# One projection moved to the end of the previous iteration, and a result tile with one buffer instead of two, in a fused two-layer transformer kernel

## Chip, cores and metric

The kernel runs on one core of one Trainium2 chip. Times are microseconds (us) on the device, from the first to the last instruction of that core and the little that lies around them.

## What is computed

Two layers over x of shape (16, 256, 128), all in float32. The change touches only the first, a self-attention with 16 heads of 8 channels, inside a residual with layer norms:

```python
def _L0_attn_ref(x, w_qkv, b_qkv, w_o, b_o):        # b=16, l=256, d=128, h=16, c=8
    qkv = jnp.einsum('bld,ed->ble', x, w_qkv) + b_qkv
    q, k, v = jnp.split(qkv, 3, axis=-1)            # each reshaped to (b, l, h, c)
    attn = jax.nn.softmax(jnp.einsum('blhc,bmhc->bhlm', q, k) * SCALE, axis=-1)
    heads = jnp.einsum('bhlm,bmhc->blhc', attn, v).reshape(b, l, d)
    return jnp.einsum('bld,ed->ble', heads, w_o) + b_o + x

x = x + _layernorm(_L0_attn_ref(_layernorm(x), ...))
x = x + _layernorm(_L0_ffn_ref(_layernorm(x), ...))   # attention over 4 heads, then a mixture of 8 experts
```

## The kernel before

The program is three blocks, one after the other: `first_layer` (to about 332 us), the second attention with the sorting of tokens, and the experts. Each engine has its own hand-written list of instructions, in order, and the engines meet at counting semaphores. Nothing reorders the lists.

**The pipeline of the first layer.** An iteration `i` of TensorE works on three batches at once. It computes the scores of batch i+1 a first time, only for the maximum of each row (`scores_for_max`, line 209, into the three banks of `psA`, head by head); it computes the scores of batch i, transposed and with the maximum subtracted (`scores`, line 226, into the three banks of `psB`); and it multiplies the exponentials by the values, four heads at a time (`attend`, line 240, into `psO`). VectorE takes the row maxima out of `psA` (`maxima`, line 331), ScalarE takes the exponentials out of `psB` (line 493). An iteration is cut into eight groups, g = 0 to 7. Each group has two heads of `scores_for_max` and two of `scores`; the groups 1, 3, 5 and 7 end in an `attend`. A head's `scores_for_max` may only start once `maxima` has emptied the bank of three heads before (semaphore `a_free`), and the same holds for `scores` and the exponentials (`b_free`).

**The small steps.** All other matmuls of the layer share one PSUM bank, `misc`, and take it in turns: `turns` is a list of the users in order, `begin(name)` on TensorE waits until every earlier user has been read out (semaphore `free`), and the engine that reads a result out counts `free` up. The users are, for each batch: `xT` (the transposed normalised input, read out by ScalarE), `q` and `k` (two matmuls each, read out by ScalarE), `v` (`prep_v`, two matmuls at line 191, read out by ScalarE in `values_in`), and `out` (`project`, the output projection, also line 191, read out by VectorE in `residual`, line 317, which adds the input and writes `r1`). `residual(i-1)` is the last thing that VectorE does in its iteration i, behind the maxima of heads 14 and 15 of batch i+1 (those of group 7) and `turn_maxima` (line 339).

**After the residual.** `residual_stats` (lines 302 and 305) follows in VectorE's next iteration, behind the first two maxima; then GpSimd's `add_attention` normalises `r1` and adds it to x, and counts `x1_ok`. GpSimd also makes `km` (`spread`, line 586, once per iteration), and, in four iterations only, prepares a bias for the experts with long operations (`bias_part`, line 617, and `bias_sum`, line 626).

Of the kernel before, what the change touches and what calls it, by code (L numbers as in the profile page):

```python
# [12 lines left out]
P = 128  # L13
# [13 lines left out]
def count(value):  # L27

    return max(value, 0) if isinstance(value, int) else value

def first_layer(nc, x, w_qkv, b_qkv, w_o, b_o, ident, identh, minus_half, xs, out, kept, loads2, loaded2, w, loads,
                loaded):

    with ExitStack() as ctx:
        def sb(name, shape, dt=F32):
            return ctx.enter_context(nc.sbuf_tensor(name, shape, dt))

        def pb(name, shape, dt=F32):
            return ctx.enter_context(nc.psum_tensor(name, shape, dt))  # L40

        def sem(name):
            return ctx.enter_context(nc.semaphore(name))
# [17 lines left out]
        mv_r = sb("mv_r", [P, 2, 2])  # L61
        nm = [sb(f"nm{k}", [P, 2]) for k in range(2)]
        ve = [sb(f"ve{k}", [P, 2]) for k in range(2)]
        rs = [sb(f"rs{k}", [P, 2]) for k in range(2)]
        xnT = sb("xnT", [P, 2, L1])
        q = sb("q", [P, SLOTS, 2, L1])
# [9 lines left out]
        on = sb("on", [P, 8, 4, C1])  # L76
        onR = sb("onR", [P, L1])
        onT = sb("onT", [P, L1])
        r1 = sb("r1", [P, 2, 2, P])
        nr = sb("nr", [P, 2, P])  # L80

        psA = pb("psA", [P, 3, 512])
# [2 lines left out]
        misc = pb("misc", [P, 512])  # L85
# [6 lines left out]
        S = {n: sem(n) for n in names}  # L92
# [4 lines left out]
        def fits(i, d):  # L97

            return 0 <= i + d <= LAST
# [6 lines left out]
        def turn(*name):  # L106

            turns[name] = len(turns)
# [4 lines left out]
            for what in ("xT", "q", "k", "v"):  # L113
                turn(what, b)
        for i in range(LAST + 2):
            for what, b in (("v", i), ("xT", i + 2), ("q", i + 2), ("k", i + 2), ("out", i - 1)):
                if 0 <= b <= LAST and (what, b) not in turns:
                    turn(what, b)

# [28 lines left out]
        def _(pe):  # L148
            T = nc.tensor

            def begin(*name):

                pe.wait_ge(S["free"], turns[name])
# [5 lines left out]
            for k in range(4):  # L159
                last = T.transpose(misc[:, k * P:(k + 1) * P], w_nat[:, k, :], ident[:, :])  # L160
# [4 lines left out]
            for k in range(2):  # L165
                for t in range(2):
                    last = T.matmul(misc[:, 2 * k + t:2 * k + t + 1], brow[0:1, k, t, :], one[:, :],
                                    start=True, stop=True)
            last = T.matmul(misc[:, 4:5], bv_row[0:1, :], one[:, :], start=True, stop=True)
# [18 lines left out]
            def token_major(lhs, k):  # L188

                for c in range(2):  # L190
                    last = T.matmul(misc[:, c * P:(c + 1) * P], lhs[:, c * P:(c + 1) * P], wvo[:, k, :],
                                    start=True, stop=True)
                last.then_inc(S["full"], 1)

            def prep_v(b):
                begin("v", b)
                token_major(xnT[:, b % 2, :], 0)

            def scores_for_max(b, n):

                h = n ^ 2
                if n == 0:
                    pe.wait_ge(S["q_ok"], 4 * b + 4)
                    pe.wait_ge(S["k_ok"], 2 * b + 2)
                    pe.wait_ge(S["km_ok"], b + 1)
                pe.wait_ge(S["a_free"], count(16 * b + n - 2))
                depth = 24 if h < 12 else C1
                for c in range(2):
                    last = T.matmul(psA[:, (16 * b + n) % 3, c * L1:(c + 1) * L1],  # L209
                                    query_part(b, h, depth, c),  # L210
                                    keys(b, h, depth, slice(0, L1)), start=True, stop=True)
                last.then_inc(S["a_full"], 1)

            def scores(b, h):

                if h % HALF == 0:
                    pe.wait_ge(S[f"mrow{h // HALF}"], 16 * HALF * (b + 1))
                if b < LAST or h < 3:
                    pe.wait_ge(S["b_free"], count(16 * b + h - 2))
                elif h < 5:  # L220
                    pe.wait_ge(S["a_free"], 16 * B1)
                else:
                    pe.wait_ge(S["b_free"], 16 * b + h - 4)
                depth = 26 if h < HALF else 27
                for c in range(2):
                    last = T.matmul(bank_of(b, h)[:, c * L1:(c + 1) * L1],  # L226
                                    keys(b, h, depth, slice(c * P, (c + 1) * P)), queries(b, h, depth, slice(0, L1)),
                                    start=True, stop=True)
                last.then_inc(S["b_full"], 1)

            def attend(b, quad):

                pe.wait_ge(S["b_free"], 16 * b + 4 * quad + 4)
                if quad == 0:
                    pe.wait_ge(S["v_ok"], b + 1)
                if quad % 2 == 0:
                    pe.wait_ge(S["o_ev"], 2 * b + quad // 2)
                for c in range(2):
                    for j in range(4):
                        last = T.matmul(psO[32 * j:32 * j + 32, (quad % 2) * L1:(quad % 2 + 1) * L1],  # L240
                                        v32[:, b % SLOTS, c, 4 * quad + j, :], pr[:, (4 * quad + j) % PRING, c, :],
                                        start=(c == 0), stop=(c == 1))
                last.then_inc(S["av_done"], 1)

            def project(b):
                pe.wait_ge(S["onT_ok"], b + 1)
                begin("out", b)
                token_major(onT, 1)

            def iteration(i):  # L250
                here, next_, done = fits(i, 0), fits(i, 1), fits(i, -1)
                for g in range(8):
                    if next_:
                        scores_for_max(i + 1, 2 * g)
                        scores_for_max(i + 1, 2 * g + 1)
                    if here and next_:
                        scores(i, 2 * g)
                        scores(i, 2 * g + 1)
                    if here and not next_ and g % 2 == 0:
                        for h in range(2 * g, 2 * g + 4):  # L260
                            scores(i, h)
                    if here and g in (3, 5, 7):
                        attend(i, g // 2 - 1)
                    if g == 0 and i >= 2 and here:
                        prep_v(i)
                    if g == 1 and done:
                        attend(i - 1, 3)
                    if g == 1 and fits(i, 2):
                        prep_x(i + 2)
                    if g in (2, 4) and fits(i, 2):  # L270
                        prep_qk(i + 2, g // 2 - 1, 0)
                        prep_qk(i + 2, g // 2 - 1, 1)
                    if g == 6 and done:
                        project(i - 1)

            pe.wait_ge(S["w_ok"], 5)
            prep_x(0)
# [18 lines left out]
        def _(dve):  # L296
            V = nc.vector

            def ln_stats(kind, b, src, dst):

                for c in range(2):
                    V.bn_stats(st[kind][:, c, :], src[:, c, :]).then_inc(S[f"stats{kind}"], 1)
                for c in range(2):
                    dve.wait_ge(S[f"stats{kind}"], 2 * b + c + 1)
                    last = V.bn_aggr(dst[:, c, :], st[kind][:, c, :])
                last.then_inc(S[f"aggr{kind}"], 1)
# [6 lines left out]
            def residual(b):  # L313
                dve.wait_ge(S["full"], turns[("out", b)] + 1)
                dve.wait_ge(S["xnb_ok"], b + 1)
                dve.wait_ge(S["x1_ok"], count(b - 1))
                V.tensor_tensor(out=r1[:, b % 2, :, :], in0=misc[:, 0:2 * P].rearrange("p (c d) -> p c d", c=2),
                                in1=xnb_all[:, 2 * b:2 * b + 2, :], op=ALU.add).then_inc(S["free"], 1)

            def residual_stats(b):  # L320
                dve.wait_ge(S["free"], turns[("out", b)] + 1)
                dve.wait_ge(S["x1_ok"], b)
                ln_stats(1, b, r1[:, b % 2, :, :], mv_r)

            def maxima(b, n):
                h = n ^ 2
# [213 lines left out]
        def _(pool):  # L540
            G = nc.gpsimd
# [48 lines left out]
            def add_attention(b):  # L590

                ln_scale(1, b, mv_r)
                for c in range(2):
                    last = G.tensor_scalar(nr[:, c, :], r1[:, b % 2, c, :], nm[1][:, c:c + 1], rs[1][:, c:c + 1],
                                           ALU.add, ALU.mult)
                last.then_inc(S["ln1_step"], 1)
                pool.wait_ge(S["ln1_step"], 4 * b + 4)
                G.tensor_tensor(x_all[:, 2 * b:2 * b + 2, :], nr[:, :, :], x_all[:, 2 * b:2 * b + 2, :],
                                ALU.add).then_inc(S["x1_ok"], 1)
# [1080 lines left out]
```

## Time and profile before

| | us |
|---|---|
| median of 3 runs | 649.26 (647.69 to 652.44) |
| the profiled execution, its own time | 649.26 |
| its span, first to last instruction | 647.5 |
| TensorE busy, of the span | 530.5 (82%) |
| VectorE busy | 454.8 (70%) |
| ScalarE busy | 373.4 (58%) |
| GpSimd busy | 327.1 (51%) |

The profiled execution's own time is its span and 1.76 us around it. The shares are means over three blocks with different limits; the change lies in the first block alone, so the rows below are of that block.

Tiles appear without the numbers of their buffers, and names that end in a digit lose it: `r` is `r1`, `v` is `v32`, `psA`, `psB` and `psO` are as in the code.

### The profile page before, as it was taken

To read this page: it belongs to the slowest core of one execution; us is meant where nothing else is said; L and a number is where in the kernel's file an instruction comes from. 1 tells how busy PE (TensorE), PEld (TensorE's weight loads), DVE (VectorE), ACT (ScalarE), POOL (GpSimd) and SP (SyncE) were. 2 spreads that over 40 slices of the span, in tenths; PEclk is the share of its full clock that TensorE was granted. 3 is DMA by queue.
4 is the path that set the end of the run, shared out by engine and by line. 5 is a ranking of instruction groups with operands and counts; after the bars stand their busy time and mean duration, and the time that the engine had idled before them with its cause. 6 is when DMAs were issued, how large, how long until landed. Compare 5 with 4: busy or idle time off the path is not lost. (4 is left out here: it accounts for less than half of the span.)

```text
span 647.5 us, 16117 instructions
## 1 busy us (share of the span) xinstructions
PE 530.5 (82%) x5228; PEld 398.6 (62%) x5228; DVE 454.8 (70%) x1285; ACT 373.4 (58%) x989; POOL 327.1 (51%) x543
## 2 busy tenths in 40 slices
PE   2899999999999999999917888887766229999920
PEld 2576666666665566666506777776655229999920
DVE  2265789888888888888534888886786605788870
ACT  1215676676676576676604988866772015677750
POOL 5141134444456555421245367767888710377776
PEclk9999999999999999999956999979995559999975
DMA  4200523110000010010110000000000222234333
GB/s 107 72 2 2 164 68 53 23 23 17 19 15 9 18 20 19 19 19 19 36 32 32 2 1 2 2 3 9 17 23 29 73 60 67 45 49 63 35 33 33
DMA packets 38100, 21.63 MB, mean 33 GB/s; under 512 B 13433, under 2 KB 36353, under 8 KB 38018
## 3 DMA queue, kind: packets, MB, share of 16 engines
q1 hardware_dynamic: 18544, 10.65, 7.2%
q0 software_dynamic: 6640, 4.92, 5.4%
q10 hardware_dynamic: 12834, 5.04, 3.1%
q8 instruction: 43, 0.70, 0.5%
q14 instruction: 39, 0.32, 0.2%
HBM read 10.11 MB, written 8.12 MB: 28 GB/s over the span
## 5 line engine op out<-in xcount | busy, mean ns | idle before, releaser
L331 DVE TENSOR_REDUCE nmax<-psA 128x2 f32<-128x512 f32 x256 | 164.9, 686 | 62.3 <-PE psA L209 61.7
L493 ACT ACTIVATE pr<-psB 128x512 f32<-128x512 f32 x250 | 136.0, 595 | 93.7 <-PE psB L226 93.6
L209 PE MATMUL psA<-km,qp 24*128 24x256 f32 x768 | 127.9, 429 | 2.2 <-DVE nmax L331 1.7
L226 PE MATMUL psB<-q,km 26*128 26x256 f32 (+1 forms) x752 | 111.6, 413 | 0.4 <-DMA q<-mT 0.4
L209 PEld LDWEIGHTS psA<-km,qp 24*128 24x128 f32 x768 | 80.9, 199 | 34.7 <-DVE nmax L331 23.2
L1602 POOL DMA_INDIRECT out<-wz,ys x39 | 63.5, 1628 | 54.4 <-ACT wz L1557 45.6
L586 POOL TENSOR_TENSOR km<-kraw,rows_of 128x768 f32<-128x768 f32 x16 | 23.5, 1468 | 120.6 <-ACT kraw L468 113.0
L226 PEld LDWEIGHTS psB<-q,km 26*128 26x128 f32 (+1 forms) x752 | 69.7, 190 | 1.5 <-DMA q<-mT 0.8
L240 PE MATMUL psO<-pr,v 128*32 128x256 f32 x1024 | 69.3, 389 | 0.1
L1165 ACT ACTIVATE prob<-psS,nbias 128x128 f32<-128x128 f32 x128 | 45.6, 381 | 12.5 <-DVE nbias L984 12.4
L1458 DVE TENSOR_TENSOR hT<-psH,e_nb1T 128x512 f32<-128x512 f32 x39 | 27.0, 692 | 31.7 <-PE psH L1419 23.8
L240 PEld LDWEIGHTS psO<-pr,v 128*32 128x32 f32 x1024 | 26.9, 110 | 32.6 <-issue 21.0
L891 PE MATMUL psS<-kT,qT 128*128 128x128 f32 x256 | 44.9, 304 | 0.0
L183 PE MATMUL misc<-xnT,wqk 128*128 128x256 f32 x128 | 40.5, 444 | 3.3 <-ACT xnT L442 1.9
L1419 PE MATMUL psH<-yT,own 128*128 128x128 f32 x312 | 42.9, 282 | 0.0
L209 PE MATMUL psA<-kraw,qp 8*128 8x256 f32 x256 | 42.7, 416 | 0.0
L1433 PE MATMUL psO<-e_w,hT 128*128 x312 | 41.2, 275 | 0.0
L1540 ACT ACTIVATE own<-e_w 128x512 f32 x39 | 24.3, 622 | 28.1 <-PEq L752 23.0
L891 PEld LDWEIGHTS psS<-kT,qT 128*128 128x128 f32 x256 | 39.2, 193 | 1.6
L1419 PEld LDWEIGHTS psH<-yT,own 128*128 128x128 f32 x312 | 39.7, 199 | 0.0
L1433 PEld LDWEIGHTS psO<-e_w,hT 128*128 128x128 f32 x312 | 38.0, 192 | 0.0
L1269 POOL DMA_INDIRECT y_sorted<-y_all,slot_i x32 | 33.5, 1046 | 8.6 <-issue 8.3
(198 smaller groups left out, 1173.6 us busy)
## 6 DMA issues: line engine op xcount, KB each, us to landing
q<-mT SPq DMA_DIRECT2D x256, 1.0 KB
ys<-y_sorted SPq DMA_DIRECT2D x39, 72.0 KB, 1.9
e_w<-W ACTq DMA_DIRECT2D x1, 2048.0 KB
e_w<-W ACTq DMA_DIRECT2D x4, 512.0 KB
xs<-x_all SPq DMA_DIRECT2D x16, 128.0 KB
out<-x_all SPq DMA_DIRECT2D x15, 128.0 KB, 3.7
x_all<-x SPq DMA_DIRECT2D x1, 1536.0 KB, 9.0
out<-wz,ys POOLq DMA_INDIRECT x39
```

Of the source, the lines that this page charges most:

```text
L183: made = T.matmul(misc[:, t * L1:(t + 1) * L1], wqk[:, k, t, :], xnT[:, b % 2, :], start=True, stop=True)
L209: last = T.matmul(psA[:, (16 * b + n) % 3, c * L1:(c + 1) * L1], query_part(b, h, depth, c), keys(b, h, depth, slice(0, L1)), start=True, ...
L226: last = T.matmul(bank_of(b, h)[:, c * L1:(c + 1) * L1], keys(b, h, depth, slice(c * P, (c + 1) * P)), queries(b, h, depth, slice(0, L1)), ...
L240: last = T.matmul(psO[32 * j:32 * j + 32, (quad % 2) * L1:(quad % 2 + 1) * L1], v32[:, b % SLOTS, c, 4 * quad + j, :], pr[:, (4 * quad + j ...
L331: V.tensor_reduce(nmax[:, b % 2, hf, :, at], psA[:, (16 * b + n) % 3, :].rearrange("p (c m) -> p c m", c=2), AX.X, ALU.max, negate=True).t ...
L493: A.activation(pr[:, h % PRING, :, :].rearrange("p c l -> p (c l)"), bank_of(b, h), ACT.Exp, scale=SCALE1).then_inc(S["b_free"], 1)
L891: last = T.matmul(at, qT2[:, n, h, c * P:(c + 1) * P], kT2[:, n, c * P:(c + 1) * P], start=False, stop=True)
L1165: A.activation(prob[:, n, c, h, :], psS[c][:, h * P:(h + 1) * P], ACT.Exp, bias=nbias[:, c, h:h + 1], scale=SCALE2, accum_out=den[:, n, c, ...
L1269: G.indirect_dma_start(y_sorted, bass.IndirectOffsetOnAxis(slot_i[:, j:j + 1], 0), y_all[:, j, :], None).then_inc(sent, 16)
L1419: last = T.matmul(psH[t % 2][:, f * P:(f + 1) * P], own[:, t % 3, f * P:(f + 1) * P], yT[:, t % 3, :], start=True, stop=True)
L1433: last = T.matmul(to, hT[:, t % 2, f, :], w["w2"][:, f, bass.ds(e, P)], start=False, stop=(f == NF - 1))
L1602: G.indirect_dma_start(out, bass.IndirectOffsetOnAxis(ids[:, t % RING, P:P + 1], 0), wz[:, t % WRING, :], None, compute_op=ALU.add).then_i ...
```

## The change

It does two things. The turn of `v` for batch i+1 is taken at the end of iteration i instead of near the start of iteration i+1: in `turns` it stands behind `out(i-1)`, and TensorE computes it in group 7, behind that group's scores and `attend`, in iterations 1 to 14. What reads it (`values_in`, in ScalarE's group 0 of iteration i+1) stays where it was. And `r1` has one buffer instead of two, so `residual(b)` itself waits until GpSimd has finished with the residual of batch b-1 (`x1_ok` at b, where it was b-1), and `residual_stats` needs no wait for that any more.

```diff
-        r1 = sb("r1", [P, 2, 2, P])
+        r1 = sb("r1", [P, 2, P])
...
-            for what, b in (("v", i), ("xT", i + 2), ("q", i + 2), ("k", i + 2), ("out", i - 1)):
+            for what, b in (("xT", i + 2), ("q", i + 2), ("k", i + 2), ("out", i - 1), ("v", i + 1)):
...
-                    if g == 0 and i >= 2 and here:
-                        prep_v(i)
                     if g == 1 and done:
                         attend(i - 1, 3)
...
                     if g == 6 and done:
                         project(i - 1)
+                    if g == 7 and i >= 1 and next_:
+                        prep_v(i + 1)
...
-                dve.wait_ge(S["x1_ok"], count(b - 1))
-                V.tensor_tensor(out=r1[:, b % 2, :, :], in0=misc[:, 0:2 * P].rearrange("p (c d) -> p c d", c=2),
+                dve.wait_ge(S["x1_ok"], b)
+                V.tensor_tensor(out=r1[:, :, :], in0=misc[:, 0:2 * P].rearrange("p (c d) -> p c d", c=2),
                                 in1=xnb_all[:, 2 * b:2 * b + 2, :], op=ALU.add).then_inc(S["free"], 1)
...
                 dve.wait_ge(S["free"], turns[("out", b)] + 1)
-                dve.wait_ge(S["x1_ok"], b)
-                ln_stats(1, b, r1[:, b % 2, :, :], mv_r)
+                ln_stats(1, b, r1, mv_r)
```

On TensorE, the end of one iteration and the start of the next stand in the kernel before as follows. The first row is the output projection of group 6 (`onT`), the next three are group 7, then come group 0 with the `v` projection (`xnT`) behind it, and group 1.

```order
184 L191 MATMUL misc<-wvo,onT 128x128 x2
185 L209 MATMUL psA<-kraw,qp 128x256 x4
186 L226 MATMUL psB<-q,kraw 128x256 x4
187 L240 MATMUL psO<-pr,v32 32x256 x8
188 L209 MATMUL psA<-km,qp 128x256 x4
189 L226 MATMUL psB<-q,km 128x256 x4
190 L191 MATMUL misc<-wvo,xnT 128x128 x2
191 L209 MATMUL psA<-km,qp 128x256 x4
192 L226 MATMUL psB<-q,km 128x256 x4
193 L240 MATMUL psO<-pr,v32 32x256 x8
```

In the changed kernel the same place on TensorE reads:

```order
184 L191 MATMUL misc<-wvo,onT 128x128 x2
185 L209 MATMUL psA<-kraw,qp 128x256 x4
186 L226 MATMUL psB<-q,kraw 128x256 x4
187 L240 MATMUL psO<-pr,v32 32x256 x8
188 L191 MATMUL misc<-wvo,xnT 128x128 x2
189 L209 MATMUL psA<-km,qp 128x256 x4
190 L226 MATMUL psB<-q,km 128x256 x4
191 L209 MATMUL psA<-km,qp 128x256 x4
192 L226 MATMUL psB<-q,km 128x256 x4
193 L240 MATMUL psO<-pr,v32 32x256 x8
```

The `v` projection has moved ahead of both scores of group 0, directly behind the `attend` of group 7, and the scores of groups 0 and 1 now follow each other with nothing between. VectorE's list has the same instructions in the same order as before.

## Rows read from the trace of the kernel before

**Rows 1.** Busy time of each engine, steady iteration: sum, then granted clock, DMA share, GB/s.
```profile
135.00:152.00 17.00, 16.98 (x216) 10.73 (x214) 14.67 (x35) 11.91 (x26) 7.05 (x14) 1.00 0.11 22
```

**Rows 2.** Timeline (start, length): the `km` of successive iterations, one an iteration.
```profile
130.98 1.47 POOL L586 TENSOR_TENSOR km<-kraw,rows_of 128x768 f32<-128x768 f32 x1 [5.68 <-ACT kraw L468]
147.91 1.47 POOL L586 TENSOR_TENSOR km<-kraw,rows_of 128x768 f32<-128x768 f32 x1 [5.68 <-ACT kraw L468]
...
198.71 1.47 POOL L586 TENSOR_TENSOR km<-kraw,rows_of 128x768 f32<-128x768 f32 x1 [5.68 <-ACT kraw L468]
218.75 1.47 POOL L586 TENSOR_TENSOR km<-kraw,rows_of 128x768 f32<-128x768 f32 x1 [7.41 <-ACT kraw L468]
237.16 1.47 POOL L586 TENSOR_TENSOR km<-kraw,rows_of 128x768 f32<-128x768 f32 x1 [5.78 <-ACT kraw L468]
```

**Rows 3.** Timeline of TensorE, from group 7 to group 1 of a steady boundary.
```profile
135.05 1.07 PE L240 MATMUL psO<-pr,v 128*32 128x256 f32 x16
136.05 0.49 PE L209 MATMUL psA<-km,qp 24*128 24x256 f32 x2
...
137.14 0.71 PE L191 MATMUL misc<-wvo,xnT 128*128 128x128 f32 x4
...
137.78 0.65 PE L209 MATMUL psA<-km,qp 24*128 24x256 f32 x2
...
139.04 1.07 PE L240 MATMUL psO<-pr,v 128*32 128x256 f32 x16
```

**Rows 4.** Timeline of VectorE at the same boundary.
```profile
134.95 1.29 DVE L331 TENSOR_REDUCE nmax<-psA 128x2 f32<-128x512 f32 x2
...
136.41 0.40 DVE L317 TENSOR_TENSOR r<-misc,xnb_all 128x256 f32<-128x256 f32 x1
...
137.21 1.29 DVE L331 TENSOR_REDUCE nmax<-psA 128x2 f32<-128x512 f32 x2 [0.40 <-PE psA L209]
```

**Rows 5.** Line 317: who waited for it (us, times).
```profile
  PEld misc L191: 4.3, 13
```

**Rows 6.** Timeline of TensorE, iteration 14, groups 2 and 3 with nothing between.
```profile
298.50 0.49 PE L209 MATMUL psA<-km,qp 24*128 24x256 f32 x2
...
299.49 1.40 PE L209 MATMUL psA<-km,qp 24*128 24x256 f32 x5
300.42 0.49 PE L226 MATMUL psB<-q,km 26*128 26x256 f32 x2
...
301.50 1.07 PE L240 MATMUL psO<-pr,v 128*32 128x256 f32 x16
```

**Rows 7.** Timeline of a late boundary (GpSimd's `bias_sum` beside VectorE's `normalise`).
```profile
240.57 2.37 POOL L626 TENSOR_TENSOR e_bias<-e_bias,e_part 128x1024 f32<-128x1024 f32 x1
240.88 2.21 DVE L355 TENSOR_TENSOR on<-oT,rden 128x128 f32<-128x128 f32 x1
241.23 1.07 PE L240 MATMUL psO<-pr,v 128*32 128x256 f32 x16
...
244.46 0.40 DVE L317 TENSOR_TENSOR r<-misc,xnb_all 128x256 f32<-128x256 f32 x1
...
244.93 0.71 PE L191 MATMUL misc<-wvo,xnT 128*128 128x128 f32 x4
...
246.70 1.07 PE L240 MATMUL psO<-pr,v 128*32 128x256 f32 x16
```

**Rows 8.** Busy time of each engine, as rows 1, one us after another late boundary.
```profile
208.00:209.00 1.00, 1.00 (x12) 0.42 (x4) 0.21 (x2) 0.00 (x0) 0.61 (x3) 0.50 0.01 1
```

**Rows 9.** Timeline: `add_attention` of a steady iteration, and of the last but one.
```profile
141.51 0.72 POOL L598 TENSOR_TENSOR x_all<-nr,x_all 128x256 f32<-128x256 f32 x1
...
324.98 0.72 POOL L598 TENSOR_TENSOR x_all<-nr,x_all 128x256 f32<-128x256 f32 x1
```

**Rows 10.** Timeline of VectorE: the last residual.
```profile
326.86 0.42 DVE L317 TENSOR_TENSOR r<-misc,xnb_all 128x256 f32<-128x256 f32 x1 [1.34 <-PE misc L191]
```

**Rows 11.** Timeline of TensorE: where the scores of heads 8 to 11 of the last batch start.
```profile
316.82 0.49 PE L226 MATMUL psA<-q,km 27*128 27x256 f32 x2 [0.91 <-DMA q<-mT]
```

More of the change, by code:

```diff
@@ L593, in add_attention @@
                 for c in range(2):
-                    last = G.tensor_scalar(nr[:, c, :], r1[:, b % 2, c, :], nm[1][:, c:c + 1], rs[1][:, c:c + 1],
+                    last = G.tensor_scalar(nr[:, c, :], r1[:, c, :], nm[1][:, c:c + 1], rs[1][:, c:c + 1],
                                            ALU.add, ALU.mult)
```

## Prediction

> **What bounds the kernel now.** Start with the busy times of a steady iteration of the first block [rows 1]. TensorE is busy 16.98 of 17 us at the full clock (granted clock 1.00, which is 2.4 GHz), VectorE 14.67, ScalarE 11.91, GpSimd 7.05. So TensorE bounds the iteration and VectorE has a little over 2 us to spare. How long an iteration is can be read from an instruction that occurs once in each: `km` starts at 130.98 and again at 147.91, a period of 16.93 us [rows 2]. From the ninth iteration on (i = 8) three periods are longer: 20.04 us (198.71 to 218.75), then 18.41 (218.75 to 237.16), and the third is like the second.
>
> Next, look at the boundary between two iterations, since that is where the moved step goes. On TensorE [rows 3]: `attend` of group 7 starts at 135.05; the next instruction, the scores of group 0, starts at 136.05; `v` at 137.14; the scores of group 1 at 137.78; `attend` of group 1 at 139.04. On VectorE at the same time [rows 4]: the maxima of heads 14 and 15 from 134.95, then the turn of the maxima, then the residual from 136.41 to 136.81, then an idle 0.40, and the next maxima at 137.21, 1.16 us after the scores of group 0 began.
>
> Third, the wait of `v` for the residual. The trace puts 4.3 us in 13 waits down to it, 0.33 each [rows 5]. That is no real wait yet: in the steady case the residual is over at 136.81, and `v` starts at 137.14 because the scores ahead of it end only then. But it says how close the two are. The residual is the instruction that empties `misc` for `v`, and it is ready 0.33 us before TensorE needs it, with a whole pair of scores (136.05 to 137.14) as cover. The change takes that cover away.
>
> **The change, part by part.**
>
> *The wait of `v` for the residual.* In its new place `v` could start at 136.05 by TensorE's own pace. It needs the residual, which needs the maxima of heads 14 and 15, and these need scores that TensorE has finished well before. Nothing in the change makes the residual earlier, so it ends at 136.81 as before. From the end of a residual to the start of a `v` that really waits there are some 0.07 us: 244.46 + 0.40 = 244.86, and `v` at 244.93 [rows 7]. So `v` starts at about 136.88, and TensorE stands still for 0.83 us. Queued behind it on TensorE is everything, first the scores of group 0; VectorE and ScalarE both wait for these.
>
> *The duration of `v`.* 0.64 us (137.14 to 137.78) [rows 3]. It now lies wholly in front of the scores of group 0, which start at 136.88 + 0.64 = 137.52 where they started at 136.05: later by 1.47 us.
>
> *What comes back where `v` was.* One would subtract the 0.64 us again between groups 0 and 1. I do not, because of a place that already looks like the new one. In iteration 14 there is no small step between groups 2 and 3 [rows 6]: the scores of group 2 start at 298.50, those of group 3 at 299.49, but they do not flow. The second head of group 3 needs the bank that VectorE is reading, and the other half of the group starts only at 300.42; `attend` follows at 301.50. That is 3.00 us from the first score to the `attend`. This fits the ring of three banks: 1.16 us from score to maxima [rows 3, 4], half of 1.29 us for the first head, some 0.1 us to hand over, 1.08 us for the scores: 2.98. The old boundary needs 139.04 - 136.05 = 2.99 us with `v` in it. So a pair of adjacent groups costs 3.0 us with or without `v` between them; `v` was free where it stood. The bound below is a pair that flows at TensorE's own pace: the first group behind a `v`, 137.78 to 139.04 = 1.26 us, and a plain one, 299.49 - 298.50 = 0.99 us, together 2.25, which would give back 0.74 us. I take 3.0 because rows 6 are the same instructions with the same wait.
>
> *Sum at a steady boundary.* `attend` of group 1 comes at 136.88 + 0.64 + 3.00 = 140.52 instead of 139.04: **+1.48 us**. Behind it all engines are shifted alike, so nothing catches up; VectorE's spare time does not help, because its chain starts with the late scores. There are 10 such boundaries (i = 1 to 7 and 11 to 13): 14.8 us.
>
> *The three late boundaries* (i = 8 to 10). Here VectorE is late already: its `on` took 2.21 us beside GpSimd's 2.37 us operation, the residual ends at 244.86, and `v` starts at 244.93 and `attend` at 246.70 [rows 7]. After the change `v` starts at the same 244.93, but the scores of group 0, which TensorE could do in part while it waited, come behind it: `attend` at 244.93 + 0.64 + 3.00 = 248.57, **+1.87 us** each, 5.6 us together. If the pair flows it is 1.12 each.
>
> *The last one* (i = 14). The last batch's heads 8 to 11 wait for a DMA with their maxima, 0.91 us [rows 11]. VectorE sends these maxima ahead of the residual, so this wait ends when it did, and most of 1.48 is lost in it. I count 0.3, between 0 and 0.6 (1.48 - 0.91).
>
> *The single `r1`.* The residual now waits until GpSimd has finished the batch before. In a steady iteration GpSimd's addition ends at 141.51 + 0.72 = 142.23 [rows 9], and the residual of that iteration comes at 136.41 + 16.93 = 153.34 [rows 2, 4]: cover 11.1 us. It is tightest at the end, 324.98 + 0.72 = 325.70 [rows 9] against 326.86 [rows 10]: 1.16 us. So 0; if that cover were gone, the overshoot alone would be paid, once. Above 0 there is nothing to gain either, for the wait removed from the statistics had been over just as long.
>
> *`misc` held longer.* It stays full from the new `v` until ScalarE's `values_in`, which keeps its place behind the exponentials of heads 0 and 1. The next user is `xT`, behind the `attend` of group 1, a full 4 us after the scores of group 0 begin; VectorE, which takes the same heads out of PSUM, would need 1.16 us to the first, 1.29 for the two and 0.40 for a tile of this size [rows 4], 2.9 in all, and I take ScalarE to be like it. Cost 0, cover about 1.1 us.
>
> Sum: 14.8 + 5.6 + 0.3 = 20.7 us. The profiled execution took 649.26 us, which is also the median, so the forecast is **670.0 us**, +3.2%. The second and third block are behind a barrier and only start later.
>
> **The rivals.**
>
> *A. TensorE's clock falls at the boundaries.* After one late boundary the granted clock was 0.50 (1.2 GHz) [rows 8], and that iteration took 20.04 us against 18.41 for its like without it: a fall costs 1.6 us [rows 2]. Before it, TensorE had stood nearly idle for over a microsecond. The change makes an idle 0.83 us at each steady boundary, and 244.93 - 242.23 = 2.70 us at each late one (its `attend` of 241.23 is issued by 242.23) [rows 7], with a second thin stretch in the pair behind it. Against it: the pairs of iteration 14 and the 0.91 us of rows 11 passed without a fall. All three late boundaries falling, where one did, gives 3.2 more, 673; every boundary gives 12 more falls, 19.6 us more, near 690. The Trainium skill, "TensorE: Matmul & The Clock Gate", section "A second HAM failure mode: psum-queue depth-cycling", says that short idle spells between groups of matmuls can make the clock swing between its two levels; by it the time would be at the upper of these figures, while the trace shows one fall at one of three such spells.
>
> *B. The pair flows.* If VectorE does not hold the adjacent groups, `v`'s old slot is given back: 0.74 us at each steady and 0.75 at each late boundary, 20.7 - 9.7 = 11.0 us, so 660. For it speaks only that VectorE has over 2 us to spare; against it rows 6.
>
> *C. No wait, and the pair flows.* If the residual is over when TensorE arrives, a boundary costs 0.64 + 2.25 = 2.89 us against 2.99: the time is unchanged, 648 to 649. It would need the residual 0.8 us earlier than in rows 4.
>
> *D. Faster.* VectorE's `on` starts at 240.88, 0.31 us after GpSimd's long operation at 240.57 [rows 7], and lasts 2.21 us for a tile of 128x128. If the new spacing brought it ahead of that operation, the three late iterations could fall from 18.41 us to the steady 16.93, 4.4 us together [rows 2], the clock's fall would go too (1.6), and with C's 1 us the kernel would take about 642. It decides at 0.31 us of relative shift. Against it: both operations hang on the same iteration's group 5 scores and keys, and move together. The Trainium skill, "SBUF — State Buffer", section "Who interferes with whom", has a VectorE instruction with two inputs in SBUF blocked by a GpSimd one that reads SBUF and was first; by that too, order decides, and the order does not change.
>
> **How the numbers follow.** A change of this kernel under 1% can hardly be told from none. Chances: the forecast 0.62; A with more than two extra falls 0.20 (673 to 690); B 0.12 (660); C 0.04; D 0.02. The forecast's own bounds: the gap after a released wait is 0.07 us, at most the 0.4 that TensorE shows at other switches, so up to 4 us more; the last boundary 0.3 either way. The range reaches down to B and up over two thirds of A: 659.5 to 682. Slower by over 1% (above 655.8) is 0.94, within 1% 0.04, faster 0.02.
>
> **What would show it.** In the profile of the changed kernel: the wait of `v` for the residual at some 0.8 us in steady iterations and 2.7 in the late ones, so 15 to 17 us in place of 4.3; `v` about 0.07 us behind the residual's end everywhere; the scores of group 1 torn, their second half 1.9 us behind group 0's start, and `attend` 3.0 behind it; `km` every 18.4 us, and every 20.3 at the late ones; the first block some 20 us longer, the others as long as before; GpSimd's addition over before each residual. The forecast is wrong if `km` comes every 17.7 us with the wait there (B), every 16.9 (C), or if the granted clock is below 1.00 behind most boundaries (A).

## The result, and the profile after

The changed kernel takes 682.36 us (median of 4 runs, 679.83 to 688.04) against 648.73 us before: slower by a ratio of 1.0484, 95% interval 1.0445 to 1.0524, which is some 31 us. The profiled execution took 679.28 us, with a span of 677.5 us where it was 647.5. The ratio leaves out the changed kernel's disturbed executions, 688.04 among them, whose mean granted clock was 0.88 where the others had 0.89 to 0.90; the two medians lie 33.6 us apart.

The first block ends with one copy to `out` that ScalarE issues: at 331.17 us before and at 363.99 us now. So the first block is 32.8 us longer, and the other two are 2.8 us shorter in this execution (647.5 - 331.17 = 316.3, 677.5 - 363.99 = 313.5). The whole loss lies where the change lies.

A steady boundary in the changed kernel, timeline of all engines; it answers to [rows 3, 4]. The columns are start, length, engine, line, operation, and the idle time before with what ended it.

```profile
139.14 1.07 PE L240 MATMUL psO<-pr,v 128*32 128x256 f32 x16
...
140.50 0.40 DVE L317 TENSOR_TENSOR r<-misc,xnb_all 128x256 f32<-128x256 f32 x1
140.95 0.71 PE L191 MATMUL misc<-wvo,xnT 128*128 128x128 f32 x4 [0.75 <-DVE r L317]
141.59 0.49 PE L209 MATMUL psA<-km,qp 24*128 24x256 f32 x2
...
142.59 1.39 PE L209 MATMUL psA<-km,qp 24*128 24x256 f32 x5
142.76 1.29 DVE L330 TENSOR_REDUCE nmax<-psA 128x2 f32<-128x512 f32 x2 [1.86 <-PE psA L209]
142.88 1.08 ACT L492 ACTIVATE pr<-psB 128x512 f32<-128x512 f32 x2 [2.52 <-PE psB L226]
143.52 0.50 PE L226 MATMUL psB<-q,km 26*128 26x256 f32 x2
...
144.59 1.07 PE L240 MATMUL psO<-pr,v 128*32 128x256 f32 x16
```

The reader is to see three things. `v` starts 0.05 us behind the residual's end (140.90), and 1.81 us behind the `attend` instead of the 1.00 at which the next instruction could start: a wait of 0.81 us (the row's own 0.75 counts from the modelled end of the `attend`). The scores of group 0 start 0.64 us behind `v`. And those of group 1, at 142.59, are torn: their second half starts at 143.52, and the `attend` comes 3.00 us behind the first score. From `attend` to `attend` that is 5.45 us, against 139.04 - 135.05 = 3.99 before [rows 3]: 1.46 us. VectorE and ScalarE, which had 0.40 and 1.06 us of idle time here, now have 1.86 and 2.52.

Who waited for the residual, the changed kernel's line 317, us and times; it answers to [rows 5].

```profile
  PEld misc L191: 22.8, 14
  PE misc L191: 16.0, 14
```

TensorE's matmuls (PE) waited for it 16.0 us in all, where before they had not waited. The 4.3 us of [rows 5] is in the row of the weight loads (PEld), which are sent ahead of their matmuls; its counterpart here is 22.8.

The late boundaries are another matter. The `km` of successive iterations, timeline of the changed kernel, answers to [rows 2]:

```profile
190.24 1.47 POOL L585 TENSOR_TENSOR km<-kraw,rows_of 128x768 f32<-128x768 f32 x1 [5.68 <-ACT kraw L467]
208.63 1.47 POOL L585 TENSOR_TENSOR km<-kraw,rows_of 128x768 f32<-128x768 f32 x1 [5.68 <-ACT kraw L467]
233.19 1.47 POOL L585 TENSOR_TENSOR km<-kraw,rows_of 128x768 f32<-128x768 f32 x1 [8.53 <-ACT kraw L467]
257.42 1.47 POOL L585 TENSOR_TENSOR km<-kraw,rows_of 128x768 f32<-128x768 f32 x1 [8.20 <-ACT kraw L467]
281.49 1.47 POOL L585 TENSOR_TENSOR km<-kraw,rows_of 128x768 f32<-128x768 f32 x1 [8.04 <-ACT kraw L467]
299.88 1.47 POOL L585 TENSOR_TENSOR km<-kraw,rows_of 128x768 f32<-128x768 f32 x1 [5.68 <-ACT kraw L467]
319.90 1.47 POOL L585 TENSOR_TENSOR km<-kraw,rows_of 128x768 f32<-128x768 f32 x1 [7.31 <-ACT kraw L467]
```

Steady iterations take 18.39 us, the late ones 24.56, 24.23 and 24.07, and one steady one 20.02. What distinguishes these is the clock. First the `v` of the first late boundary, which waited for 2.60 us:

```profile
216.37 1.22 PE L191 MATMUL misc<-wvo,xnT 128*128 128x128 f32 x4 [2.60 <-DVE r L317]
```

Then the stretch around it; columns are PE, PEld, DVE, ACT, POOL busy, the granted clock, DMA share and GB/s. It answers to [rows 8].

```profile
215.00:216.00 1.00, 0.00 (x0) 0.00 (x0) 0.97 (x4) 0.00 (x0) 0.89 (x3) 1.00 0.03 8
216.00:217.00 1.00, 0.63 (x3) 0.63 (x4) 0.32 (x1) 0.00 (x0) 0.92 (x3) 0.67 0.00 0
217.00:218.00 1.00, 1.00 (x7) 0.78 (x10) 0.00 (x0) 0.00 (x0) 0.51 (x1) 0.50 0.10 18
...
226.00:227.00 1.00, 1.00 (x13) 0.50 (x6) 0.12 (x1) 0.01 (x1) 0.00 (x0) 0.71 0.00 0
227.00:228.00 1.00, 1.00 (x8) 0.62 (x11) 1.00 (x2) 1.00 (x2) 0.00 (x0) 1.00 0.00 0
```

TensorE is idle for more than two us, its granted clock falls to 0.50 (1.2 GHz) as the work resumes, and stays there for ten us. `v` itself has records of 1.22 us there in place of 0.71.

### The profile page after: what moved, and what is told of

It is laid out like the page before. It is cut to its first block and busy times, and to the rows that moved or that the text cites. A ratio compares the mean times of both kernels' runs of the same rounds, so it can differ in the third digit from the quotient of the medians.

```text
span 677.5 us, 16101 instructions
## 1 busy us (share of the span) xinstructions
PE 552.5 (82%) x5228; PEld 415.3 (61%) x5228; DVE 455.5 (67%) x1285; ACT 373.1 (55%) x989; POOL 326.6 (48%) x543
## 5 line engine op out<-in xcount | busy, mean ns | idle before, releaser
L209 PE MATMUL psA<-km,qp 24*128 24x256 f32 x768 | 139.6, 446 | 1.0 <-POOL km L585 0.5
L226 PE MATMUL psB<-q,km 26*128 26x256 f32 (+1 forms) x752 | 118.9, 434 | 0.8 <-DMA q<-mT 0.8
L209 PEld LDWEIGHTS psA<-km,qp 24*128 24x128 f32 x768 | 91.0, 209 | 33.7 <-DVE nmax L330 23.2
L226 PEld LDWEIGHTS psB<-q,km 26*128 26x128 f32 (+1 forms) x752 | 73.4, 202 | 1.8 <-DMA q<-mT 1.2
L240 PE MATMUL psO<-pr,v 128*32 128x256 f32 x1024 | 71.9, 401 | 0.1
L1164 ACT ACTIVATE prob<-psS,nbias 128x128 f32<-128x128 f32 x128 | 45.5, 380 | 10.4 <-DVE nbias L983 10.3
L560 POOL TENSOR_SCALAR ve<-mv_r 128x2 f32<-128x2 f32 x16 | 3.8, 236 | 87.0 <-DVE mv_r L305 87.0
L1176 ACT ACTIVATE qT<-psQK,u_col 32x256 f32<-32x256 f32 x64 | 29.7, 465 | 15.0 <-DVE kT L1055 14.4
```

What stands on the lines that cost most here:

```text
L226: last = T.matmul(bank_of(b, h)[:, c * L1:(c + 1) * L1], keys(b, h, depth, slice(c * P, (c + 1) * P)), queries(b, h, depth, slice(0, L1)), ...
L1164: A.activation(prob[:, n, c, h, :], psS[c][:, h * P:(h + 1) * P], ACT.Exp, bias=nbias[:, c, h:h + 1], scale=SCALE2, accum_out=den[:, n, c, ...
L1176: last = A.activation(qT2[mine, (m - 1) % 2, h, :], psQK[mine, 0:L1], ACT.Identity, bias=u_col[mine, 0:1])
```

## The experiments

**The single buffer alone, and the move alone.** In the first, the kernel before has only the edits of `r1`; in the second, the changed kernel has two buffers and the old waits.

```diff
-                dve.wait_ge(S["x1_ok"], b)
-                V.tensor_tensor(out=r1[:, :, :], ...
+                dve.wait_ge(S["x1_ok"], count(b - 1))
+                V.tensor_tensor(out=r1[:, b % 2, :, :], ...
```

> The kernel before with the single buffer of r1 alone. Theory (the residual's new wait is covered by 11.1 us in a steady iteration and by 1.16 us at the tightest place): the same time as before, 647 to 650 us, km every 16.93 us. Rival (the new wait on x1_ok holds VectorE): up to the whole loss of the change, 680 us, with VectorE idle ahead of the residual.

> The changed kernel with two buffers of r1 and the old waits, so the v projection's move alone. Theory: the same as the changed kernel, 679 to 684 us, km every 18.39 us. Rival: part of the loss belongs to r1, and it comes out well below 679.

Measured: 647.83 us for the single buffer alone, ratio 0.9977 (0.9948 to 1.0005), `km` every 16.93 us. The move alone: 685.65 us, ratio 1.0567 (1.0489 to 1.0646), `km` every 18.39 us, late ones 24.39, 24.14 and 24.89, and one steady one of 23.18:

```profile
117.23 1.47 POOL L586 TENSOR_TENSOR km<-kraw,rows_of 128x768 f32<-128x768 f32 x1 [5.67 <-ACT kraw L468]
140.41 1.47 POOL L586 TENSOR_TENSOR km<-kraw,rows_of 128x768 f32<-128x768 f32 x1 [10.47 <-ACT kraw L468]
```

The time of the move alone lies 1.65 us above what was expected, and its interval overlaps that of the changed kernel. The buffer costs nothing; the move is all of it. The kernel with the single buffer alone had two falls of the clock among its late iterations (19.99, 18.40 and 19.94 us) where the kernel before had one (20.04, 18.41 and 18.40 us), so the same late boundaries do not always bring the same number of falls.

**The residual first.** VectorE does `residual(i-1)` ahead of the maxima of group 7.

```diff
+                    if g == 7 and done:
+                        residual(i - 1)
                     if next_:
                         maxima(i + 1, 2 * g)
...
-                    if g == 7 and done:
-                        residual(i - 1)
```

> The changed kernel with VectorE's residual ahead of the maxima of group 7 instead of behind them, so that v has nothing to wait for in a steady iteration. Theory (0.82 us of the 1.46 at a boundary are the wait, 0.64 are v's own time, which nothing covers any more): the wait goes and the 0.64 stay, km every 17.6 us; the late boundaries lose most of their idle time too (v about 1.3 us behind the attend in place of 2.7), so the clock falls less there; 657 to 662 us. Rival 1 (the wait is all of it): km every 16.9 us, 650 us or less. Rival 2 (the wait is only covered time, the torn pair of scores sets the pace): km stays at 18.4, 680 us.

Measured: 656.33 us, ratio 1.0101 (1.0043 to 1.0160), just under the interval expected. The same boundary on TensorE:

```profile
136.24 1.07 PE L240 MATMUL psO<-pr,v 128*32 128x256 f32 x16
137.24 0.71 PE L191 MATMUL misc<-wvo,xnT 128*128 128x128 f32 x4
137.88 0.49 PE L209 MATMUL psA<-km,qp 24*128 24x256 f32 x2
...
138.87 1.40 PE L209 MATMUL psA<-km,qp 24*128 24x256 f32 x5
139.80 0.49 PE L226 MATMUL psB<-q,km 26*128 26x256 f32 x2
```

`v` follows the `attend` by 1.00 us, no wait, and the scores are torn as before. `km` comes every 17.57 us: 0.82 us less than in the changed kernel (the wait), 0.64 more than before (`v` itself). The two shares of the 1.46 are thereby shown. The late iterations took 18.81, 23.46 and 20.45 us.

**`v` behind group 1.** The kernel before, with one condition changed, so that groups 0 and 1 are adjacent and nothing is waited for.

```diff
-                    if g == 0 and i >= 2 and here:
+                    if g == 1 and i >= 2 and here:
                         prep_v(i)
                     if g == 1 and done:
                         attend(i - 1, 3)
```

> The kernel before with the v projection one group later, behind the scores of group 1 and ahead of their attend; the groups 0 and 1 are adjacent as in the changed kernel, and v waits for nothing. Theory (v was free between the two groups, because the ring of three banks holds adjacent groups to 3.00 us with or without it): 0.6 to 0.9 us more in each iteration, km every 17.6 to 17.9 us, 656 to 661 us. Rival (adjacent groups flow at TensorE's pace and v's place does not matter): km every 16.8 to 16.9, 647 to 649 us.

Measured: 659.27 us, ratio 1.0193 (1.0144 to 1.0242), `km` every 17.57 us in steady iterations, and 19.04, 22.13 and 19.04 us in the late ones, the middle one with a fall of the clock. On TensorE:

```profile
136.96 0.49 PE L209 MATMUL psA<-km,qp 24*128 24x256 f32 x2
...
137.95 1.39 PE L209 MATMUL psA<-km,qp 24*128 24x256 f32 x5
138.88 0.49 PE L226 MATMUL psB<-q,km 26*128 26x256 f32 x2
...
139.96 0.71 PE L191 MATMUL misc<-wvo,xnT 128*128 128x128 f32 x4
140.60 0.64 PE L240 MATMUL psO<-pr,v 128*32 128x256 f32 x8
```

`v` comes 3.00 us behind the first score, where in the old order the `attend` was. So `v` was free between the groups and costs its 0.64 us on either side of them.

**Keeping TensorE busy at the late boundaries.** Six matmuls whose result nobody reads, in the changed kernel.

```diff
+                    if g == 7 and 8 <= i <= 10:
+                        for _ in range(6):
+                            T.matmul(psO[:, L1:2 * L1], ident[:, :], xnT[:, (i + 1) % 2, :], start=True, stop=True)
                     if g == 7 and i >= 1 and next_:
                         prep_v(i + 1)
```

> The changed kernel with six matmuls of 128x256 more on TensorE at each of the three late boundaries, between the attend of group 7 and v; their result goes into the unused half of psO and is overwritten. Theory (the idle 2.6 us bring TensorE's clock down, and that costs some 4 us each): the granted clock stays at 1.00 there, and the three periods of 24.6, 24.2 and 24.1 us become about 20.3, which is what v's own time and the wait come to; 12 us less in all, 667 to 672 us. Rival (the clock falls for another reason, or the late boundaries cost that much without it): periods as before, 680 us or more.

Measured: 670.18 us, ratio 1.0322 (1.0264 to 1.0381), against 1.0484 for the changed kernel: 10 us less by the ratios, 12 by the medians, with more work. The first filled boundary:

```profile
217.07 1.07 PE L240 MATMUL psO<-pr,v 128*32 128x256 f32 x16
218.07 2.86 PE L275 MATMUL psO<-xnT,ident 128*128 128x256 f32 x12
220.76 0.70 PE L191 MATMUL misc<-wvo,xnT 128*128 128x128 f32 x4
221.39 0.49 PE L209 MATMUL psA<-km,qp 24*128 24x256 f32 x2
```

`v` has its 0.70 us of the full clock, and the late iterations take 20.26, 20.25 and 20.25 us. So the idle time brought the clock down, and that costs 24.29 - 20.25 = 4.0 us at each late boundary (24.29 is the mean of 24.56, 24.23 and 24.07). One steady iteration of this execution, which has no filling, took 23.19 us.

**Holding GpSimd's addition.** One more wait, in the changed kernel and in the kernel before; a third kernel has it with the early residual.

```diff
                 pool.wait_ge(S["bias_ok"], f)
+                pool.wait_ge(S["norm_ok"], 2 * (f + 7) + 1)
                 G.tensor_tensor(w["bias"][:, :], w["bias"][:, :], w["part"][:, :], ALU.add)
```

> The changed kernel with GpSimd's long addition (bias_sum) held until VectorE's normalise of that iteration is done, so that the two no longer meet. Theory: VectorE's on takes 0.3 us again, the late boundaries become steady ones, km every 18.39 us throughout, 3 x 5.9 us less: 662 to 667 us. Rival (the late boundaries are slow for another reason): 680 us as before.

> The kernel before with the same hold of GpSimd's addition. Theory: its late periods of 20.04, 18.41 and 18.40 us become 16.93, and the fall of the clock goes with them: 6 us less, 641 to 645 us. Rival: GpSimd's later addition delays the next norm or km, and the time is given back: 648 us or more.

> The changed kernel with the early residual and with GpSimd's addition held. Theory: only v's own uncovered 0.64 us is left at each of 13 boundaries, against the kernel before with the addition held: km every 17.6 us throughout, about 8 us above that kernel, 650 to 653 us. Rival (the two repairs overlap, or the wait comes back elsewhere): above 657 us.

Measured: the changed kernel with the wait 669.51 us, ratio 1.0314 (1.0259 to 1.0368); above what was expected. Its late iterations are steady ones of 18.39 us, as expected, but one later steady one took 23.17. The kernel before with the wait: **641.80 us, ratio 0.9885** (0.9843 to 0.9928), which is faster than both kernels. All its iterations take 16.93 us. A late place in it, GpSimd and VectorE, answers to [rows 7]:

```profile
201.63 0.29 DVE L355 TENSOR_TENSOR on<-oT,rden 128x128 f32<-128x128 f32 x1
202.09 2.37 POOL L627 TENSOR_TENSOR e_bias<-e_bias,e_part 128x1024 f32<-128x1024 f32 x1 [0.84 <-DVE on L355]
```

`on` takes 0.29 us where it took 2.21. The kernel with both repairs took 652.12 us, 17.57 us in every iteration. The spans of these last two in their profiled executions are 647.9 - 639.5 = 8.4 us apart, and 13 boundaries of 0.64 us are 8.3; their medians are 10.3 us apart.

**What tears the pair.** Three kernels, all from the changed one with GpSimd's addition held. One takes the maxima over `psA[...][:, :, 0:P]` and leaves out the other half of the keys, one takes the exponentials over `0:P` and leaves out the other half of the queries, and one does both. Where exponentials are left out, `pr` holds ones.

> The changed kernel with GpSimd's addition held, and each row maximum taken over half of the keys only (the other half is left out), so that VectorE empties a bank of psA in about half the time. Theory A (VectorE's ring of three banks alone tears the adjacent groups 0 and 1): the 3.00 us from the first score of group 0 to the attend of group 1 fall to 2.3 to 2.7. Theory B (ScalarE's exponentials hold the ring of psB just as long, the first ends at 1.28 + 0.60 us): they stay at 2.9 to 3.0. Under both the residual comes some 0.6 us earlier, so the wait of v falls from 0.75 to between 0 and 0.4.

> As the run with half the maxima, and each exponential also over half of the queries only (the other half is left out; pr holds ones there). Theories A and B both: nothing tears the pair any more, 2.25 us in place of 3.00, and an iteration takes 16.9 to 17.2 us although v stands where the change puts it. Rival (TensorE or something else makes the pair slow): 3.0 us and 18 us.

> The changed kernel with GpSimd's addition held and only the exponentials over half of the queries (the other half left out; pr holds ones there), the maxima whole. Theory A (VectorE holds the pair): 3.00 us unchanged, km every 18.39 us. Theory B' (ScalarE alone holds it): the pair falls to 2.3 to 2.7 us.

Measured, one run each. Half the maxima: 655.41 us, `km` every 17.85 us, the wait of `v` 0.22 us in place of 0.75, as expected, and TensorE:

```profile
139.77 0.49 PE L209 MATMUL psA<-km,qp 24*128 24x256 f32 x2
...
140.77 1.13 PE L209 MATMUL psA<-km,qp 24*128 24x256 f32 x5
...
141.43 0.75 PE L226 MATMUL psB<-q,km 26*128 26x256 f32 x2
...
142.76 0.42 PE L240 MATMUL psO<-pr,v 128*32 128x256 f32 x4
```

The second half of group 1 starts earlier (1.66 us behind the first score instead of 1.93), but the `attend` still comes at 2.99. Half the exponentials alone: 667.54 us, and again 143.80 - 140.81 = 2.99; steady iterations took 18.33 us, two of them 23.1. With both halved: 646.99 us, and 140.68 - 137.90 = 2.78:

```profile
137.90 0.49 PE L209 MATMUL psA<-km,qp 24*128 24x256 f32 x2
...
139.07 0.76 DVE L330 TENSOR_REDUCE nmax<-psA 128x2 f32<-128x256 f32 x2 [1.86 <-PE psA L209]
...
139.56 0.54 PE L226 MATMUL psB<-q,km 26*128 26x256 f32 x2
...
140.68 1.07 PE L240 MATMUL psO<-pr,v 128*32 128x256 f32 x16
```

So shortening one reader alone gives nothing back, and shortening both gives 0.21 us: each ring holds the pair at 3.0 by itself, VectorE's through `psA` and ScalarE's through `psB`. But the pair did not come down to the 2.25 us expected, and the iteration took 17.57 us, not 16.9 to 17.2. The timeline tells where the rest lies: the first reader starts 139.07 - 137.90 = 1.17 us behind the first score, as in the changed kernel (142.76 - 141.59), the second half of group 1 follows 0.49 us later (0.76 there), and the `attend` 1.12 us behind that (1.07 there). The prediction's own sum for the ring, with half of 0.76 us in place of half of 1.29, comes to 1.16 + 0.38 + 0.1 + 1.08 = 2.72 us; the expected 2.25 left out that the first reader cannot start sooner. No run shortened those 1.17 us, so the remaining half microsecond is told from the timeline and not shown by an experiment, and a share of TensorE's own in it, the rival of the run with both halved, is not excluded.

**Filling every boundary.** The changed kernel with the addition held, and two matmuls whose result nobody reads at the boundaries of iterations 1 to 13 (the same lines as above, with `1 <= i <= 13` and `range(2)`).

> The changed kernel with GpSimd's addition held and two matmuls of 128x256 more on TensorE at each boundary of iterations 1 to 13, between the attend of group 7 and v, about as long as the idle 0.75 us there; their result is overwritten. Theory (in the run with the addition held, the single period of 23.17 us among those of 18.39 is a fall of the clock that the short idle times and the torn pairs bring on now and then): no period above 18.6 us, at most 0.1 us more in each for the filling; 662 to 667 us, with less spread. Rival (the fall has nothing to do with the idle time of the wait, and the torn pair is enough): a fall as before in some runs, 669 us.

Measured: 660.76 us (659.89 to 662.95), ratio 1.0198 (1.0156 to 1.0240), 9 us below the same kernel without the filling (669.51 us), and just under the interval expected. `km` comes every 18.44 us in all iterations, the granted clock from 93 to 327 us is 1.00 (0.98 over 93 to 321 in the kernel without filling). Not all of the 9 us is the boundaries' clock. The first block ends at 344.62 us with the filling and at 350.11 without: 5.5 us, of which the one fall is 4.8. The other 3.8 us of the two profiled spans (658.2 and 667.5) lie behind the first block, where nothing is filled: the clock, which is low there in both, came back at about 359 us in the one and at about 371 in the other.

That the short waits bring the clock down now and then shows best over all the profiles. In the five kernels whose `v` waits 0.75 us at an unfilled steady boundary (the changed one, the move alone, the one filled at the late boundaries only, the one with the addition held, and the one with half the exponentials) the clock fell in 6 of 51 steady iterations from 80 us on. In the eight where that wait is 0.38 us or none, it fell in none of 84, though in 54 of these the groups 0 and 1 are adjacent. So the adjacent pair is not enough, and the wait of 0.75 us has a part in it.

## Why the prediction was right or wrong

The forecast was 670.0 us, 20.7 more than before; the ratio of 1.0484 puts the changed kernel at 680.7 on the same scale, 31.4 more. The forecast's own bounds (4 us up) do not reach that. The range did, by the part of rival A that it took in (673 and up; its end at 682 is about half of the way from 673 to 690, not two thirds). What came is rival A with three falls of the clock more than before, which had been given 0.20 against 0.62 for the forecast. That the time lies inside the range is owed to A and not to the sum.

**Right: the steady boundary.** Its +1.48 us was measured at 1.46, with each part in its place: the wait 0.81 for 0.83, `v`'s own time 0.64, the pair of groups 3.00. The choice of 3.0 over 2.25 decided between 670 and rival B's 660 (`km` every 17.7 us, measured 18.39), and it rested on one place of the old trace that looked like the new one [rows 6]. The run with `v` behind group 1 shows the choice directly. The reason given for it was half of the truth: the text named VectorE's ring alone, and the runs with halved work show that ScalarE's holds just as long. One comparison mixed two rows: the forecast of 15 to 17 us of waiting "in place of 4.3" sets matmuls (16.0 measured) against weight loads.

**Right: the late boundaries without the clock.** Forecast +1.87 us; with TensorE kept busy they take 20.25 us, 1.85 above the 18.40 of before.

**Right: the single `r1`.** No cost, as measured alone. The tightest cover, forecast at 1.16 us, reads in the changed kernel:

```profile
357.81 0.72 POOL L597 TENSOR_TENSOR x_all<-nr,x_all 128x256 f32<-128x256 f32 x1
...
359.68 0.42 DVE L317 TENSOR_TENSOR r<-misc,xnb_all 128x256 f32<-128x256 f32 x1 [1.34 <-PE misc L191]
```

359.68 - 358.53 = 1.15 us, and the wait is for TensorE.

**Right: `misc` held longer.** No cost. In the steady boundary above, ScalarE reads `v` out from 143.84 to 144.23 us, 2.64 behind the first score where 2.9 was estimated, and ahead of the `attend` at 144.59; TensorE does not wait for it.

**Wrong: the clock, the term that failed.** The sum took every boundary at the clock it had before and left further falls to rival A, at 1.6 us each. All three late boundaries fell, and each cost 4.0 us: 12.1 us that the sum does not have, against 20.7 that it has. The price of 1.6 came from the one late boundary of the kernel before where the clock fell [rows 2, 8]. There it was down for under four us:

```profile
207.00:208.00 1.00, 1.00 (x13) 0.89 (x15) 1.00 (x5) 0.90 (x3) 0.61 (x1) 0.67 0.02 2
210.00:211.00 1.00, 1.00 (x13) 0.25 (x6) 0.32 (x1) 0.24 (x1) 0.92 (x3) 0.62 0.02 2
```

Behind 2.6 us of no work it stayed down for ten. The cost goes with how long the clock is down: under four us cost 1.6, some seven cost 3.1 (the middle late iteration with `v` behind group 1), ten cost 4.0 at a late boundary and 4.8 at a steady one. What decides the length stays open. It is not the idle time alone, since the same wait of 0.75 us led to a fall of 1.6 us in the changed kernel and to falls of 4.8 in four others (23.18, 23.19, 23.17, and 23.08 and 23.11). Nor does the stretch before it tell whether the clock falls: the one in which TensorE "had stood nearly idle for over a microsecond" has four records in the 1.5 us up to 205.29; the next late boundary has the same four in the 1.5 us up to 243.75, and there the clock did not fall.

The place and the cause were rival A's; its weight and its price were too small. The Trainium skill, "TensorE: Matmul & The Clock Gate", section "A second HAM failure mode: psum-queue depth-cycling", tells of a kernel in which frequent short idle spells between groups of matmuls made the clock swing between its two levels. With a fall at every boundary, rival A put the time near 690; the trace agrees with the direction, with four falls in 13 boundaries and not with one at each.

**Wrong in size: the last boundary.** 0.3 us was counted, 0.9 measured: the wait for the DMA of the maxima was not used up but shrank from 0.91 [rows 11] to 0.35.

```profile
349.66 0.49 PE L226 MATMUL psA<-q,km 27*128 27x256 f32 x2 [0.35 <-DMA q<-mT]
```

The forecast held that this wait ends when it did. In this execution it ended later, because SyncE's copies of the maxima, sixteen in a row, took 13.73 us to send where they took 12.82 before. It need not be so: in the two kernels with filling they took 12.83 us, TensorE did not wait for them at all, and from the `attend` of group 7 to the third `attend` behind it there were 8.9 us against 8.43 before, so that the last boundary cost 0.5, inside the 0 to 0.6 of the forecast. Why a row of copies is slower at times stays open.

**Rivals C and D** did not occur. D's meeting of VectorE's `on` with GpSimd's addition stayed as it was, since both moved together: `on` still starts 0.31 us behind it (212.35 and 212.04). But its mechanism is real: one wait on GpSimd that puts `on` first removes the loss, in the kernel before 7 us. The Trainium skill, "SBUF — State Buffer", section "Who interferes with whom", says that the one that starts second is blocked. The trace agrees: `on` takes 0.29 us when first and 2.21 when second.

The sum over the first block, in the profiled executions, from the periods of `km` and the boundaries outside them: 10 steady boundaries of 1.46 us are 14.6; three late ones 5.6 without the clock and 12.1 for it; the last 0.9; the fourth fall 1.6; less the 1.6 of the one fall of before. That is 33.2 us, against 32.8 measured.

## What to carry to other kernels

A step that sits between two groups held back by their readers is free, and moving it to where the engine has no such slack costs its whole length, even where nothing is waited for; look for a place in the old trace where the step is already missing, and take the cost from there. Before moving a step ahead of work, ask which work was the cover of its wait: here 0.33 us of margin [rows 5] stood behind a pair of scores of 1.09 us. And price an idle TensorE at more than its idle time, since the clock that falls behind it can cost more than the wait did: 4.0 us behind 2.6, and at times 4.8 behind 0.75.

## What was not expected of the hardware

Useless work made a kernel faster: six matmuls in each of three waits saved 10 to 12 us, by keeping the granted clock at 1.00. Two in each of 13 waits of 0.75 us saved 9, of which some 5 is the boundaries' clock. The cost of a fall of the clock is not one number: it was 1.6, 3.1, 4.0 or 4.8 us, by how long the clock stayed down, and equal waits of 0.75 us led to the cheapest and to the dearest.
